# Two variance sums computed by ScalarE's accumulating squares instead of VectorE reductions, in a two-layer graph kernel

## The edit

Both squares are split into eight, one per tile of 64 columns, each with its sum accumulated into one column of the variance tile by ScalarE. VectorE's two reductions, and the two semaphores that led to them, are gone; the waits that protected the variance tile move to ScalarE.

```diff
             def square_last(j):
                 act.wait_ge(lcen_ok, j + 1)
                 if j >= 1:
-                    act.wait_ge(lvar_ok, j)
-                act.activation(att_out[:, :, :], l_cen[:, :, :], ACT.Square, scale=D ** -0.5).then_inc(lsq_ok, 1)
+                    act.wait_ge(lstd_ok, j)
+                for g in range(TP):
+                    last = act.activation(att_out[:, g, :], l_cen[:, g, :], ACT.Square, scale=D ** -0.5,
+                                          accum_out=l_var[:, g:g + 1])
+                last.then_inc(lvar_ok, 1)
...
             def square_early(d):
                 act.wait_ge(acen_ok, d + 1)
                 if d >= 1:
-                    act.wait_ge(avar_ok, d)
+                    act.wait_ge(astd_ok, d)
                     act.wait_ge(d_ares, 32 * (d - 1))
-                act.activation(resa[:, :, :], h1a[:, :, :], ACT.Square, scale=D ** -0.5).then_inc(asq_ok, 1)
+                for g in range(TA):
+                    last = act.activation(resa[:, g, :], h1a[:, g, :], ACT.Square, scale=D ** -0.5,
+                                          accum_out=vara[:, g:g + 1])
+                last.then_inc(avar_ok, 1)
...
-            def variance_early(d):
-                dve.wait_ge(asq_ok, d + 1)
-                if d >= 1:
-                    dve.wait_ge(astd_ok, d)
-                dve.tensor_reduce(vara[:, :], resa[:, :, :], AX.X, ALU.add).then_inc(avar_ok, 1)
-
...
-            def variance_last(j):
-                dve.wait_ge(lsq_ok, j + 1)
-                if j >= 1:
-                    dve.wait_ge(lstd_ok, j)
-                dve.tensor_reduce(l_var[:, :], att_out[:, :, :], AX.X, ALU.add).then_inc(lvar_ok, 1)
```

More of the change, by code:

```diff
@@ L331, in gnn_two_layer_kernel @@
         lcen_ok = sem("lcen_ok")
-        lsq_ok = sem("lsq_ok")
         lvar_ok = sem("lvar_ok")
@@ L347, in gnn_two_layer_kernel @@
         acen_ok = sem("acen_ok")
-        asq_ok = sem("asq_ok")
         avar_ok = sem("avar_ok")
@@ L1288, in _ @@
                     search(qs[0], 0)
-                if k < EARLY:
-                    variance_early(k)
                 if last:
@@ L1306, in _ @@
                     running_sums(js[0], 1)
-                if last:
-                    variance_last(js[0] - 1)
                 if c is not None:
@@ L1330, in _ @@
                     running_sums(j, 0)
-                    variance_last(j - 1)
                     running_sums(j, 1)
@@ L1336, in _ @@
                     centre_last(PAIRS - 1)
-                    variance_last(PAIRS - 1)
                     finish_last(PAIRS - 1)
```

## The program it belongs to

```python
h = maximum(layernorm(x), 0)
x = x + tanh(segment_softmax_attention(h, src, dst, W, att_src, att_dst) + bias)   # layer 0, per node
h = maximum(layernorm(x), 0)
x = x + layer1(h, edge_attr, src, dst)   # messages, segment sums, two-layer MLP on every node

def layernorm(x):
    m = mean(x, -1); v = var(x, -1)
    return (x - m) / sqrt(v + 1e-5)
```

## Baseline

| what | us |
|---|---|
| median of 3 runs (lowest, highest) | 1523.63 (1519.83, 1524.41) |
| the profiled execution, its span | 1523.81, 1522.0 |
| busy, whole span: PE, VectorE (DVE), ScalarE (ACT), GpSimd (POOL) | 1000.5, 1148.7, 865.0, 1068.3 |
| busy in 250 to 500 us: PE, DVE, ACT, POOL | 165.1, 226.3, 135.4, 201.8 |
| variance reductions of the last rows (L1251), 25 of them, median each | 0.656 |
| variance reductions of the early units (L1118), 16 of them, median each | 0.676 |
| squares of the last rows (L713) and the early units (L732), median each | 0.615, 0.619 |
| gathers of destination rows (L639), 200 of them, median each, sum | 1.209, 257.3 |
| VectorE's waits for a pair's gathers (L1012), in 18 of 25 steps | 54.5 |

### One profiled run, no edit

One profiled execution on the slowest core, in us unless ns is written; L12 is line 12 of the kernel. 1 busy time (PEld: TensorE's weight loads), 2 busy tenths in 40 slices (PEclk: granted clock), 3 DMA queues, 4 the chain that ended last, 5 costly groups with the idle time before them and its releaser, 6 DMA issues.

```text
span 1522.0 us, 15476 instructions
## 1 busy us (share of the span) xinstructions
PE 1000.5 (66%) x3848; PEld 571.9 (38%) x3848; DVE 1148.7 (75%) x1830; ACT 865.0 (57%) x1918; POOL 1068.3 (70%) x808
## 2 busy tenths in 40 slices
PE   1777567666666534452688788888887788888800
PEld 1566345455456534341333333333333222222200
DVE  5877689899988888985899999999996455655400
ACT  1565546464555444432567676676765788888600
POOL 7788888888787788503878786878810287777777
PEclk9655555556566555555688887888888799999855
DMA  3333224344443333324466665765754233333211
GB/s 83 92 79 96 67 72 99 80 103 99 90 95 87 85 72 78 82 49 105 108 160 166 149 152 139 186 161 134 167 133 113 73 83 76 86 81 83 47 18 18
DMA packets 141157, 150.12 MB, mean 99 GB/s; under 512 B 104595, under 2 KB 106727, under 8 KB 141070
## 3 DMA queue, kind: packets, MB, share of 16 engines
q1 hardware_dynamic: 102670, 123.36, 32.6%
q0 software_dynamic: 38400, 25.78, 9.5%
HBM read 90.93 MB, written 58.00 MB: 98 GB/s over the span
## 4 chain that ended last, share of the span: by engine, by line
POOL 35%; PE 24%; issue 18%; DVE 12%; ACT 8%; DMA 3%; SPq 1%; DVEq 0%; ACTq 0%
POOL keep L639 14%; POOL keep L636 13%; POOL out_dram L661 7%; PE psum_all L1677 5%; PE psum_all L1707 4%; PE psum_all L1742 3%; ACT c1t L822 3%; PE psum_all L1696 3%; PE psum_all L1762 2%; DVE n_sum L1351 2%; DVE x1n L1348 2%; PE psum_all L1687 2%; DMA decay<-decay_dram 2%; ACT n_sq L808 2%; ACT ends L875 2%
## 5 line engine op out<-in xcount | busy, mean ns | idle before, releaser
L650 POOL DMA_INDIRECT keep<-table,table_i x200 | 320.1, 1601 | 162.7 <-issue 162.7
L661 POOL DMA_INDIRECT out_dram<-keep,last_idx x200 | 240.7, 1204 | 163.2 <-DVE keep L1473 91.7
L639 POOL DMA_INDIRECT keep<-in_x_dram,dst_i x200 | 257.3, 1287 | 61.0 <-issue 61.0
L636 POOL DMA_INDIRECT keep<-in_x_dram,src_i x200 | 249.0, 1245 | 63.6 <-issue 60.7
L1542 PE MATMUL psum_all<-key_diff,side 100*125 100x126 f32 x400 | 124.9, 413 | 47.3 <-ACT side L694 46.9
L1677 PE MATMUL psum_all<-c1t,wc 96*64 96x500 f32 x336 | 139.5, 788 | 2.1 <-ACT c1t L822 2.1
L1518 PE MATMUL psum_all<-ident,wh 125*65 125x125 f32 x200 | 52.7, 417 | 133.8 <-DVE acc L1209 74.1
L678 ACT ACTIVATE e_sq<-e_cen 125x64 f32<-125x64 f32 x400 | 95.8, 241 | 61.1 <-DVE e_cen L1020 61.1
L1542 PEld LDWEIGHTS psum_all<-key_diff,side 100*125 100x125 f32 x400 | 100.9, 310 | 77.6 <-issue 40.3
L822 ACT ACTIVATE c1t<-psum_all,bc 96x500 f32<-96x500 f32 x168 | 105.7, 666 | 42.4 <-PE psum_all L1707 40.6
L1707 PE MATMUL psum_all<-h1t,wc_bh 64*96 64x500 f32 x168 | 95.6, 650 | 49.6 <-ACT c1t L822 49.6
(11 more groups left out here) (199 smaller groups left out, 2523.0 us busy)
## 6 DMA issues: line engine op xcount, KB each, us to landing
xn<-in_x_dram SPq DMA_DIRECT2D x42, 480.0 KB
out_dram<-resn SPq DMA_DIRECT2D x42, 480.0 KB
src_b<-src_dram SPq DMA_DIRECT2D x25, 390.6 KB
decay<-decay_dram SPq DMA_DIRECT2D x25, 253.9 KB
last_dram<-last_t SPq DMA_DIRECT2D x50, 125.0 KB, 3.2
last_b<-last_dram SPq DMA_DIRECT2D x25, 250.0 KB, 6.0
same_b<-same_dram SPq DMA_DIRECT2D x25, 250.0 KB, 6.7
fill_dram<-fill SPq DMA_DIRECT2D x25, 250.0 KB, 4.5
```

What stands on the lines that cost most here:

```text
L636: pool.indirect_dma_start(out=keep[:, t, 0, :], out_offset=None, in_=x, in_offset=bass.IndirectOffsetOnAxis(ap=src_i[:, t:t + 1], axis=0)) ...
L639: pool.indirect_dma_start(out=keep[:, t, 1, :], out_offset=None, in_=x, in_offset=bass.IndirectOffsetOnAxis(ap=dst_i[:, t:t + 1], axis=0)) ...
L650: pool.indirect_dma_start(out=keep[:, t, 0, :], out_offset=None, in_=table, in_offset=bass.IndirectOffsetOnAxis(ap=table_i[:, t:t + 1], ax ...
L661: pool.indirect_dma_start(out=out, out_offset=bass.IndirectOffsetOnAxis(ap=last_idx[:, t:t + 1], axis=0), in_=keep[:, t, 0, :], in_offset= ...
```

## Measured

Change in run time: +0.50%.

| what | before | after |
|---|---|---|
| median of 11 runs, us (lowest, highest) | 1522.07 (1519.76, 1527.12) | 1529.59 (1526.33, 1533.78) |
| ratio after to before, 95% interval | | 1.0050 (1.0037 to 1.0063) |
| profiled execution, its span, us | 1523.81, 1522.0 | 1528.85, 1527.1 |
| VectorE busy, ScalarE busy, us | 1148.7, 865.0 | 1124.5, 919.7 |
| start of the last gather of pair 20 (the 336th of 400), us | 529.41 | 533.51 |

A forecast was written before the change was run, and what follows sets the result against it. GpSimd's gathers were taken to bound the kernel up to about 528 us, VectorE to be on the path after. The terms -0.7 - 6 + 1.5 + 1.3 + 1 = -2.9 us gave 1520.7 us, range 1514 to 1529 us.

The forecast's parts named there:

- VectorE's saved time there is worth nothing: Up to about 528 us: the removed VectorE time, 16 x 0.676 us and most of 25 x 0.656 us, is off the path.
- the held gather is let go as much earlier: nine steps x 0.67 = 6 us off GpSimd's row: Steps from 200 to 430 us: e_prod comes 0.68 us earlier, so the gather held until its end is released earlier; 6 us saved.
- VectorE's phase against the gathers is fixed: Steps from 200 to 430 us: each step starts when a pair has landed, so VectorE keeps its timing relative to the gathers.
- The 1.5 us taken off for other operations that shift: GpSimd's row: other operations shift too and may hold gathers that are free today; 1.5 us lost.
- The final layernorm of the attention phase: End of the phase: one ScalarE square of 0.63 us becomes eight of 0.241 us ahead of the table load; 1.3 us more.
- The 1 us for the steps that attend two pairs: Steps that attend two pairs: each loses some 0.3 us, about 1 us in all.
- The 0.7 us saved once in the stretch that VectorE bounds: After 528 us: VectorE is on the path but mostly waits for PE's projection behind the removed reduction; 0.7 us saved once.
- The strongest way to the other side: VectorE's two-input operations fall on more gather starts, some 0.5 us in each of 15 steps; 1533 us with the longer tail.

## Review

### Why the prediction was wrong

The main cause of the 7.5 us: taking the two reductions out of VectorE's program moves its operations with two SBUF inputs against the starts of GpSimd's gathers, and these operations hold back more of the gathers than before. The gathers bound the kernel up to 530 us. What those of pairs 1 to 20 take beyond their usual 1.21 us rose from 17.3 to 21.4 us, 4.1 us of the 5.1 us by which the two traced executions differ; the last layernorm of the attention phase, now 1.4 us longer, is the other part.

The four operations that hold are e_prod (a pair's centred rows times the attention vectors, 125x1024, 1.20 us), s1a (a sum of the early units), x_dst and the row sum written to keep (both of the last rows). Of the 4.1 us, e_prod's own holds are 1.6 us (14.9 to 16.5) and the other operations' the rest. That these holds are the main cause, and not ScalarE's longer work, is shown by taking the greatest holder away: with one input of e_prod in PSUM the kernel without the change takes 1514.1 us and the one with it 1511.2 us, so the loss is gone though ScalarE does all its new work. The 2.9 us of gain there are no fixed worth of the change: the traced stretch is 4.6 us with the change and 8.6 us without, so once more it is how the remaining operations fall on the gathers.

Point by point:

- That the attention phase is bound by GpSimd's gathers up to about 528 us, and that VectorE's saved time there is worth nothing, was right. VectorE was 24 us less busy, and waited for its pairs 76.6 us where it had waited 54.5 us.
- The step that failed: "the held gather is let go as much earlier: nine steps x 0.67 = 6 us off GpSimd's row". e_prod did come 0.6 us earlier against its pair, and it does hold the gathers. But its holds between 200 and 430 us fell from 11.4 to 9.8 us only, 1.6 us in place of 6. The prediction counted on the same gather being held, only for less time. In seven of the nine steps a 65x500 scan stands directly ahead of e_prod, and there the hold begins with the scan: a gather that began at 315.41 us, 0.9 us before e_prod, took 3.20 us. Scan and e_prod together last some 2.3 us and the gathers come every 1.51 us, so no shift of both gets out of the way: moving them forward can bring the gather before into the scan, and that one waits longer (the one at 215.40 us after the change began 0.27 us into the scan and took 3.18 us). The holds of these seven steps were 9.4 us before and 9.0 us after. In the two steps without this scan ahead of e_prod the hold fell by 0.6 us each, as forecast.
- "VectorE's phase against the gathers is fixed" held only in part. Before, the held gathers of the nine steps began 8.3 to 9.3 us after VectorE's sums of their step, and after the change 7.6 to 9.2 us.
- The 1.5 us taken off for other operations that shift was the second miss. Holds by e_prod outside those nine steps rose by 3.2 us (2.5 us of it before 200 us, in steps that the prediction did not count), and those by s1a, x_dst and the row sums by 2.7 us (1.6 to 4.3), against 0.4 us of small softmax scans that vanished. The sum on GpSimd's row was +4.1 us where -4.5 us was forecast. That is 8.6 us of the 10.4 us between the forecast change, -2.9 us, and the measured one, +7.5 us.
- The final layernorm of the attention phase was forecast at 1.3 us more and measured 1.4 us more (4.84 us from the centring to the normalised rows, 3.44 us before).
- The 1 us for the steps that attend two pairs did not come: from VectorE's sums of pair 24 to the last centring of rows (l_cen) it is 60.97 us before and 60.98 us after. The 0.7 us saved once in the stretch that VectorE bounds was 0.3 us (from the sums of pair 20 to those of pair 24 104.55 and 104.29 us).
- The strongest way to the other side was named much as it came, two-input operations on the starts of more gathers, at 1533 us; with a chance of 0.15 for anything slower by over 0.3% it was given too little.

A page of the Trainium skill bears on the holds: "SBUF — State Buffer", section "Who interferes with whom", says that a VectorE instruction with two SBUF inputs contends with a GpSimd instruction that reads SBUF, and that the port pair the two share is an exclusive lock. The traces agree: a gather held by such an operation ended 1.07 us after the operation's end, and with e_prod's second input in PSUM none was held by it. By that rule alone the window would be e_prod's own 1.2 us; the 44 gathers that began in the scan ahead, before e_prod, and were held show it wider, and there the measurement decides.

What stays open: with ScalarE's new squares and VectorE's old order the kernel took 1526.0 us, 4.4 us over the kernel before, and only 1.4 us of it, the final layernorm, is seen in the trace, whose execution at 1523.9 us was one of the faster ones. With VectorE's new order and ScalarE's old squares (the variances left out and a constant 1 in their place) it was 1526.2 us. With only the last rows' part of the change it was 1526.5 us, and its trace, of an execution of 1523.0 us, shows no more stretch of the gathers than before. The ratios of the first two, 1.0026 and 1.0042, add up to more than the 1.0050 of both together; the intervals allow that the parts simply add, but also that they don't. So up to some 3 us may come with ScalarE's longer work in a way that no trace here shows, be it by its later results moving VectorE's operations against the gathers or otherwise. Each kernel has one trace, so how much of its gathers the median execution holds is not known. ScalarE's work is not enough for a loss by itself: where e_prod holds nothing, the same work comes with a gain of 2.9 us.

### What to carry to other kernels

When GpSimd's row of gathers sets the pace, VectorE time is not what counts there; what counts is which VectorE operations read two inputs from SBUF and which gathers begin in them, or, for e_prod here, in the scan directly ahead. Taking such an operation's second input from PSUM was worth 7.5 us here without the change and some 19 us (by the ratios 1.0050 and 0.9924) with it; moving the operations in time by leaving out the reductions cost 4.1 us of the gathers' time. Before a change in the order of a tuned loop is costed, list each two-input operation with the gathers that begin in it over all steps, not only over those that look bad.

### What was not expected of the hardware

- The hold can reach back over the instruction ahead. A scan (65x500, 1.24 us) alone stretched no gather by more than 0.01 us; directly ahead of an e_prod with two SBUF inputs it kept every gather that began 0.12 us or more after its start, and before e_prod (44 of 44), until e_prod had ended, up to 2.1 us. Seven gathers that began 0.05 us or less after the start of such a scan were not held. With e_prod's second input in PSUM, 0 of 15 such gathers were held.
- It was seen with this scan ahead of e_prod only. Five gathers that began 0.15 us or more into a short scan (under 0.3 us) directly ahead of e_prod took 1.21 us, and so did 39 that began 0.12 us or more into the reduction or copy ahead of x_dst. Why the hold starts early behind the 65x500 scan, the traces don't show; e_prod waits for no semaphore there that is still open.
- A 125x512 operation with two SBUF inputs (0.69 us) stretches a gather by at most 0.5 us, e_prod with the scan by up to 2.1 us. Where a gather began 0.03 us or less after the start of such an operation (19 cases, none of them an e_prod behind the scan), the gather took 1.21 us and the operation was the longer one, 0.72 to 0.76 us in place of 0.69 (e_prod 1.26 us, once).
- Eight squares with sums take 243 ns each from start to start (0.24 us and a read of the accumulator of 0.19 us that overlaps the next), 2.0 us for 125x512, where one square without sums takes 0.62 us and VectorE's reduction 0.66 us. At the end of the attention phase, where VectorE waits for them, the split cost 1.4 us.
